# W2 read in runs of two rows, and a fifth transposed weight chunk kept in DRAM

### What is the reference?

```
B, DIM, C = 512, 512, 64 ; INTER = 128        # x: [B, DIM, C], W1: [C, INTER, DIM], W2: [C, DIM, INTER]
h = einsum('bdc,cid->bci', x, W1) + b1
h = relu((h - m1) * (g1 * rsqrt(v1 + 1e-5)) + be1)
y = einsum('bci,cdi->bcd', h, W2) + b2
y = (y - m2) * (g2 * rsqrt(v2 + 1e-5)) + be2
out = sigmoid(transpose(y, (0, 2, 1)))          # [B, DIM, C]
```

### What was edited?

W2 is loaded with each partition taking two neighbouring rows of a channel (a run of 1 KB where it was 512 B), by two transfers per lot, one for the even and one for the odd partitions. Even partitions hold one channel of a pair, odd ones the next. The transposed columns therefore come out in another order: ScalarE's copy into `wt` reads the bank with a step of two, VectorE's add reads its bank by (d, r, c), and the scales of layer 2 are put into the same order by one more copy. The second chunk of W2 joins `KEPT`: it is stored in four pieces in the first half, in the first tile of output chunk 1, and in the second half its lots, scalings, transposes and copies are replaced by four loads of a piece. The loads of chunk 2's first six lots go ahead of those four.

```diff
-    KEPT = [(0, 1), (0, 2), (0, 3), (1, 0)]
+    KEPT = [(0, 1), (0, 2), (0, 3), (1, 0), (1, 1)]
...
+                    rows = W2[c, bass.ts(j, P), :].rearrange("(pair two) (d r) i -> two d pair (r i)", two=2, r=2)
+                    for two in range(2):
+                        sp.dma_start(raw[home][two::2, :, :].rearrange("p (pair r) i -> p pair (r i)", r=2),
+                                     rows[two]).then_inc(raw_loaded[home], 16)
...
-                for k in range(2, CHUNKS):
-                    load_lots(half, 1, k, 0, LOTS)
+                if is_loaded(half, 1, 1):
+                    load_lots(half, 1, 2, 0, RAW + MORE)
+                    for p in range(PIECES):
+                        load_kept(1, 1, p)
+                    load_lots(half, 1, 2, RAW + MORE, LOTS)
+                else:
+                    load_lots(half, 1, 2, 0, LOTS)
+                load_lots(half, 1, 3, 0, LOTS)
...
                     def next_of_phase2(g):
-                        prep(half, 1, k + 1, g, prep_bank)
+                        if not is_loaded(half, 1, k + 1):
+                            prep(half, 1, k + 1, g, prep_bank)
...
+                made = banks[g % len(banks)][:, :]
+                place = wt[:, g * BANK:(g + 1) * BANK]
+                if phase == 1:
+                    made = made.rearrange("p (c r d two) -> p c two r d", c=GC // 2, r=2, two=2)
+                    place = place.rearrange("p (c two r d) -> p c two r d", c=GC // 2, r=2, two=2)
+                nc.scalar.activation(place, made, ACT.Copy).then_inc(prep_copied, 1)
...
-                output_tile(half, k, 0, nothing)
+                def keep_second(g):
+                    if (half, k) == (0, 1) and g % SPAN == SPAN - 1:
+                        store_kept(1, 1, g // SPAN)
+                output_tile(half, k, 0, keep_second)
...
-                    nc.vector.tensor_tensor(out_tile(half, k, t)[:, :, g * GC:(g + 1) * GC],
-                                            mm_bank[g % MM_BANKS][:, :].rearrange("p (c d) -> p d c", c=GC),
-                                            shifts[:, :, g * GC:(g + 1) * GC], ALU.add).then_inc(group_taken, 1)
+                    place = out_tile(half, k, t)[:, :, g * GC:(g + 1) * GC].rearrange("p (d r) c -> p d r c", r=2)
+                    shift = shifts[:, :, g * GC:(g + 1) * GC].rearrange("p (d r) c -> p d r c", r=2)
+                    nc.vector.tensor_tensor(place, mm_bank[g % MM_BANKS][:, :].rearrange(
+                        "p (c r d) -> p d r c", c=GC, r=2), shift, ALU.add).then_inc(group_taken, 1)
```

More of the change, by code:

```diff
@@ L99, in squeeze_expand_gate_kernel @@
         prm2 = [spread[:, k * E2:(k + 1) * E2] for k in range(7)]
-        scale1, shift1, scale2 = prm1[1], prm1[0], prm2[1]
+        scale1, shift1, scale2 = prm1[1], prm1[0], prm2[3]
         psum = [ctx.enter_context(nc.psum_tensor(f"bank{k}", [P, BANK], fp32)) for k in range(8)]
@@ L217, in squeeze_expand_gate_kernel @@
         homes = [lot_home(*lot) for lot in all_lots]
-        lot_uses = {lot: homes[:n + 1].count(homes[n]) for n, lot in enumerate(all_lots)}
+        lot_dmas = [2 if phase == 1 else 1 for _, phase, _, _ in all_lots]
+        lot_uses = {lot: sum(dmas for home, dmas in zip(homes[:n + 1], lot_dmas) if home == homes[n])
+                    for n, lot in enumerate(all_lots)}
         lot_before = {lot: next((all_lots[m] for m in range(n - 1, -1, -1) if homes[m] == homes[n]), None)
@@ L250, in load_lot @@
                     sp.wait_ge(prep_made, items(*before[:3], LOT * before[3] + LOT - 1))
-                if RAW <= home < RAW + MORE and (j - 1) * LOTS + q < RAW + MORE:
+                if RAW <= home < RAW + MORE and (before is None or before[:2] != (half, phase)):
                     if raw[home] is turned2:
@@ L257, in load_lot @@
                 c = slice(q * LOT * GC, (q + 1) * LOT * GC)
-                src = (W1[c, :, bass.ts(j, P)].rearrange("c i d -> i c d") if phase == 0 else
-                       W2[c, bass.ts(j, P), :].rearrange("c d i -> d c i"))
-                sp.dma_start(raw[home][:, :, :], src).then_inc(raw_loaded[home], 16)
+                if phase == 0:
+                    sp.dma_start(raw[home][:, :, :], W1[c, :, bass.ts(j, P)].rearrange("c i d -> i c d")
+                                 ).then_inc(raw_loaded[home], 16)
+                else:
[3 more added lines that the diff above has]
+                                     rows[two]).then_inc(raw_loaded[home], 16)
             load_x(0, 0, 0, 0)
@@ L380, in scale2 @@
                     pool.wait_ge(bn2_ready, 1)
-                scale_lot(half, 1, k, q, s2t[:, k, :, :].rearrange("p c two -> p (c two)")
+                scale_lot(half, 1, k, q, s2t[:, k, :, :].rearrange("p c r -> p (c r)")
                           [:, q * LOT * GC:(q + 1) * LOT * GC])
@@ L408, in _ @@
                             turn_rows(half, 1)
-                        scale2(half, k, q)
+                        if not is_loaded(half, 1, k):
+                            scale2(half, k, q)
                 if half < HALVES - 1:
@@ L568, in copy_prep @@
                         act.wait_ge(kept_stored[g // SPAN], 16 * (KEPT.index(tuple(kept)) + 1))
-                nc.scalar.activation(wt[:, g * BANK:(g + 1) * BANK], banks[g % len(banks)][:, :],
-                                     ACT.Copy).then_inc(prep_copied, 1)
+                made = banks[g % len(banks)][:, :]
[4 more added lines that the diff above has]
+                nc.scalar.activation(place, made, ACT.Copy).then_inc(prep_copied, 1)
             def store_kept(phase, j, p):
@@ L691, in next_of_phase2 @@
                 def next_of_phase2(g):
-                    act.wait_ge(group_made, products(half, 1, k, LAST_T, g))
-                    copy_prep(half, 1, k + 1, g, prep_bank)
+                    if not is_loaded(half, 1, k + 1):
+                        act.wait_ge(group_made, products(half, 1, k, LAST_T, g))
+                        copy_prep(half, 1, k + 1, g, prep_bank)
                 def first_of_next_half(g):
@@ L831, in layer2_step @@
                     step(nc.vector.tensor_tensor(b, b, g_, ALU.mult))
+                    step(nc.vector.tensor_copy(scale2.rearrange("p (r d two) -> p two d r", r=2, two=2),
+                                               g_.rearrange("p (two d r) -> p two d r", two=2, r=2)))
                 elif n == 9:
@@ L853, in _ @@
                     dve.wait_ge(bn_turned, 2)
-                    nc.vector.tensor_copy(s2t[:, :, :, :].rearrange("p k c two -> p two k c"),
+                    nc.vector.tensor_copy(s2t[:, :, :, :].rearrange("p k c r -> p r k c"),
                                           scale2_bank[:, 0:CHUNKS * C].rearrange(
-                                              "p (two k c) -> p two k c", k=CHUNKS, two=2)
+                                              "p (r k c) -> p r k c", k=CHUNKS, r=2)
                                           ).then_inc(bn2_ready, 1)
```

### Where does the old version spend its time?

The page is one execution under the profiler, slowest core; times in us unless marked ns, Lnnn a source line. Parts: engine busy times, 40 slices in busy tenths (PEclk is TensorE's granted clock), DMA queues, the critical chain, the costliest instruction groups (busy, mean ns, idle before and its releaser), DMA issues.

```text
span 704.7 us, 14737 instructions
## 1 busy us (share of the span) xinstructions
PE 664.2 (94%) x5892; PEld 656.6 (93%) x5892; DVE 489.6 (69%) x827; ACT 412.3 (58%) x612; POOL 411.5 (58%) x322
## 2 busy tenths in 40 slices
PE   2989999999999999999999999899999999999992
PEld 1989999999998999999998999899999999999992
DVE  2659877486565797888866555455568898698872
ACT  1546546546677776667664544344477666666662
POOL 1768788787799518162506787788888715271100
PEclk9999999999999999999999999999999999999997
DMA  9999998999949689999999889878694579998487
GB/s 322 295 276 347 336 353 300 377 348 310 337 171 334 206 312 350 331 360 351 345 411 370 313 324 418 323 289 334 229 376 154 181 240 362 358 355 318 204 334 294
DMA packets 125860, 221.07 MB, mean 314 GB/s; under 512 B 4768, under 2 KB 104800, under 8 KB 105312
## 3 DMA queue, kind: packets, MB, share of 16 engines
q1 hardware_dynamic: 114032, 136.13, 58.2%
q10 hardware_dynamic: 11760, 83.99, 29.8%
HBM read 136.09 MB, written 84.02 MB: 312 GB/s over the span
## 4 chain that ended last, share of the span: by engine, by line
PE 70%; DMA 13%; DVE 6%; POOL 4%; issue 3%; SPq 2%; ACT 1%; POOLq 0%; ACTq 0%; DVEq 0%
PE bank L464 26%; PE bank L478 23%; PE bank L426 13%; DMA raw<-L_rec_W 8%; PE bank L442 8%; DMA slot<-r_x 4%; DVE raw L733 2%; POOL raw L362 2%; DVE spread L758 2%; POOL packed L374 1%; DVE slot L775 1%; SPq L244 1%; DVE h L724 1%; DMA turned<-L_rec_W 1%; SPq L277 0%
## 5 line engine op out<-in xcount | busy, mean ns | idle before, releaser
L464 PE MATMUL bank<-turned,wt 128*128 128x128 f32 x2048 | 272.1, 276 | 2.6 <-ACT turned L559 1.9
L464 PEld LDWEIGHTS bank<-turned,wt 128*128 128x128 f32 x2048 | 249.3, 192 | 4.9 <-ACT turned L559 3.8
L478 PE MATMUL bank<-wt,h 128*128 128x128 f32 x2048 | 246.6, 275 | 1.2 <-DVE slot L775 1.2
L374 POOL COPY packed<-slot 128x512 f32<-128x512 f32 x168 | 196.2, 1173 | 87.5 <-PE bank L426 44.1
L478 PEld LDWEIGHTS bank<-wt,h 128*128 128x128 f32 x2048 | 237.2, 192 | 1.8 <-issue 1.2
L559 ACT ACTIVATE turned<-bank 128x512 f32<-128x512 f32 x256 | 152.1, 595 | 113.2 <-PE bank L426 113.1
L724 DVE TENSOR_TENSOR h<-bank,h 128x512 f32<-128x512 f32 x192 | 132.3, 690 | 107.9 <-PE bank L464 107.8
L775 DVE TENSOR_TENSOR slot<-bank,spread 128x512 f32<-128x512 f32 x224 | 152.7, 689 | 33.4 <-PE bank L478 24.9
L569 ACT ACTIVATE wt<-bank 128x512 f32<-128x512 f32 x192 | 113.5, 595 | 106.2 <-PE bank L442 98.8
L597 ACT ACTIVATE slot<-slot 128x1024 f32<-128x1024 f32 x112 | 115.1, 1052 | 44.5 <-DVE slot L775 44.2
L362 POOL TENSOR_TENSOR raw<-raw,s2t 128x1024 f32<-128x1024 f32 x40 | 75.5, 1901 | 85.4 <-DMA raw<-L_rec_W 85.4
(11 more groups left out here) (56 smaller groups left out, 184.5 us busy)
## 6 DMA issues: line engine op xcount, KB each, us to landing
slot<-r_x SPq DMA_DIRECT2D x64, 1024.0 KB, 10.3
out<-slot ACTq DMA_DIRECT2D x56, 1024.0 KB, 8.0
raw<-L_rec_W SPq DMA_DIRECT2D x68, 512.0 KB, 9.8
kept_w<-wt ACTq DMA_DIRECT2D x16, 1024.0 KB, 6.9
wt<-kept_w SPq DMA_DIRECT2D x16, 1024.0 KB, 4.9
out<-spread ACTq DMA_DIRECT2D x8, 1024.0 KB, 7.9
spread<-L_rec_W SPq DMA_DIRECT2D x12, 512.0 KB, 11.5
turned<-L_rec_W SPq DMA_DIRECT2D x8, 512.0 KB, 9.9
```

The costliest lines, as they stand in the source:

```text
L374: nc.gpsimd.tensor_copy(packed_of(half, j, t, g)[:, :, :], x_tile(half, t)[:, :, g * GC:(g + 1) * GC].rearrange("p d c -> p c d")).then_in ...
L464: mm = nc.tensor.matmul(mm_bank[g % MM_BANKS][:, c * P:(c + 1) * P], wt_c[:, g * GC + c, :], turned[g % 2][:, c, :], start=True, stop=True)
L478: mm = nc.tensor.matmul(mm_bank[g % MM_BANKS][:, c * P:(c + 1) * P], h[:, g * GC + c, t * P:(t + 1) * P], wt_c[:, g * GC + c, :], start=Tr ...
```

### How long did it take before?

| | |
|---|---|
| profiled execution | 706.53 us, span 704.7 us |
| PE (TensorE matmul) busy | 664.2 us, 94% |
| DVE (VectorE) busy | 489.6 us, 69% |
| ACT (ScalarE) busy | 412.3 us, 58% |
| POOL (GpSimd) busy | 411.5 us, 58% |
| chain that ended last | PE 70%, DMA 13%, DVE 6%, POOL 4% |
| DMA | 221.07 MB, mean 314 GB/s |
| granted TensorE clock | 0.993 of full speed |

### What did the forecast say?

TensorE was taken to bound the expand stages. From 710.0 us, 1.9 us for removed transposes and 1 us for TensorE's small waits gave 707.0 us, range 702.5 to 711.5.

### Faster or slower?

Run time stayed within half a per cent, up by 0.4%.

The changed kernel takes 711.78 us, the median of 22 runs (707.83 to 717.0), against 709.13 us for the kernel before over 22 runs (705.23 to 713.25). The ratio is 1.004, with a 95% interval of 1.0022 to 1.0059: slower by 0.4%. The prediction was 707.0 us, in a range of 702.5 to 711.5.

What follows compares the result with a forecast made beforehand.

Steps and rivals of the forecast that it cites:

- the longer runs: W2 loads: 3 us of DMA saved per chunk of 4.19 MB, 12 us over the first half's four chunks.
- the netting of DMA time: First half: 12 us saved on W2 against 10.5 us for the added store; DMA full, perhaps 1 us gained.
- The rival that was named: First half: copies of chunk 2's weights wait for the added store, TensorE held 11.8 us, 720 us; over 1% slower 0.06.
- The gain on TensorE: Second half's output chunk 0: 7.0 us of transposes leave TensorE; VectorE's adds and shuffles let 1.9 us show.
- The altered access patterns: Changed reads by ScalarE's copy and VectorE's add: priced at zero.
- The four loads of pieces: Second half: they start as the old weights are used up and have most of a tile to land.

### Why was the prediction wrong?

**The main cause.** The store of the added 4.19 MB in the first half costs about 9.9 us: without it, and all else as changed (the second half then loads another stored chunk in its place), the kernel takes 702.7 us (ratio to before 0.9900), with it 711.78 us (1.0040). That is more than the two gains of the change together, 4.7 us from the longer runs and 2.4 us from the chunk that need not be made again: 9.9 - 4.7 - 2.4 = 2.8 us, the measured loss. The three are differences along one row of kernels, so they must add up; the profiles bear them out on their own. There the first half's expand stage took 147.0 us before, 154.8 us in the changed kernel and 145.3 us without the store; the second half's took 137.2, 131.4 and 131.3 us.

**The step that failed** was the netting of DMA time: longer runs save 12 us over the first half's four chunks of W2, the store takes 10.5 us, DMA is full there, so little changes. The sizes are not what failed: by the profiles the longer runs saved 8 us of DMA time over those chunks and the store took 9 us, which also nets to almost nothing. But a sum over the stage is not what TensorE waits for. The stage has loads of weights that are asked for only when a buffer comes free, and they bind by when they land. Without the store, the two such loads that bind in output chunk 2 landed 8.2 us after they were asked for. With it, four pieces of 1 MB go out within 6 us, behind four output stores of 1 MB and some 5 us ahead of these loads. The same bytes, stored at the same place from a tensor that nobody waits for, gave 710.27 us. There the loads were asked for at 283.32, some 12 us before they were needed (TensorE ran dry at 297.5, and GpSimd's scaling in between takes 1.9 us); all four pieces were still under way, the first load took 16.8 us, and TensorE stood idle 4.6 us. From the first add of chunk 1's second tile to the first of chunk 2, 28.2 us passed, where 20.3 had. With the same bytes spread over the four chunks only one piece was under way at that point, the loads landed in 8.3 us although the DMA share ahead of them was 1.00 as well, that loss went, and the kernel took 705.53 us. So the backlog of stores ahead of these loads tells the two cases apart, and the DMA share does not. About 4.5 us of the store's price stayed, part of it where the second half's first loads wait.

The Trainium skill says on its page "DMA: Bandwidth & Descriptors" (Issuing engines are not separate DMA queues) that DMAs from different engines run on the same 16 DMA engines and interleave. The traces agree: a store issued by ScalarE doubled the landing time of a load issued by SyncE, 8.2 us to 16.8 us.

**The rival that was named** came true in its cost: the added bytes through a full DMA, 11.8 us, against 9.9 measured. Its time, 720 us, was too long mainly because it counted only 1.9 us of gain. Its mechanism was only half right. It had the copies of chunk 2's weights wait for the store. With that wait taken out and the bytes left, 7.3 us of the 9.9 stayed; the wait itself is worth 2.6 us, at the edge of what the intervals tell apart, and the loads are the larger part.

**The range** reached to 711.5 us, and that the time came out only 0.3 us above it is luck: a cost of 9.9 us that had been put at nothing stood against gains of 7.1 us where 2.9 had been forecast.

**The gain on TensorE was right in kind.** 7.0 us of transposes leave it, and only 1.9 us were forecast to show, since VectorE's adds and shuffles hold the tile. The trace shows 2.5 us at that place; by the timed runs loading the chunk on top of the longer runs saved 2.4 us (704.33 to 702.7 us), with intervals that overlap. VectorE was then the limit as said, at 1.245 us a group and not at 1.33: the 1.33 seen before had been TensorE's pace. What was not foreseen is that the two gains overlap. The second half's expand stage, 137.2 us before, took 133.9 us with the longer runs alone, 131.7 us with the chunk loaded and short runs, and 131.4 us with both.

**The longer runs were mis-sized.** They were priced at 3 us of DMA per chunk of W2, and 1 us of time. They save 2.0 us of DMA per chunk (410 to 396 us over seven chunks) and, alone, 4.7 us of time (704.33 us against 709.31). In the profile of that kernel 1.7 us of it lie in the first half's expand stage (145.3 us) and 3.3 us in the second half's. TensorE's waits there for lots (loads of eight channels of weights) scaled by GpSimd, 1.4 and 1.1 us in the profile before, are gone; the rest was not traced to its waits. Combined with the store the layout gains less: with the kept chunk and runs of 512 B the ratio was 1.0071, with long runs 1.0040, a difference of 2.2 us.

**The altered access patterns** were priced at zero, and that held: the add takes 694 ns where it took 689, ScalarE's copy 596 where it took 595. The four loads of pieces in the second half did not hold TensorE up; no wait for them stands among TensorE's waits.

**What stays open** is how much of the 9.9 us is the burst of four pieces and how much the bytes wherever they stand; 2.8 and 4.5 us are the readings, each good to some 2 us or worse, besides the 2.6 us of the copies' wait. Where in the stage a store of this size would be free was not tried. In the second half's squeeze stage every kernel with a part of the change has a profile 1.7 to 2.7 us longer than the one profile of before, most of it at one wait for x (TensorE idle 1.9 us before, 2.4 to 3.0 us after); why is not known.

### What carries over to other kernels?

Here a transfer added to a stage whose DMA is nearly full could not be netted against savings elsewhere in the stage. Look for the loads that are issued late because a buffer comes free late, and ask what their landing time becomes when the new bytes are queued in front of them; a full DMA share alone does not tell. A kept result is worth the smaller of what the bottleneck saves and what the next engine lets through (here 2.5 of 7.0 us), and it has to pay for its own store. When one part of a change gains and the other loses, time them apart: here the layout alone was 0.7% faster.

### What did the hardware show that was not expected?

A wait of TensorE can cost more than its own length. With the store's bytes in the way and no copy waiting, TensorE stood idle 4.61 us and then worked slower (its timeline):

```profile
296.43 1.06 PE L493 MATMUL bank<-wt,h 128*128 128x128 f32 x8
302.10 1.11 PE L457 MATMUL bank<-ident,raw 128*128 128x128 f32 x4 [4.61 <-POOL raw L376]
303.01 1.91 PE L493 MATMUL bank<-wt,h 128*128 128x128 f32 x8
304.71 1.06 PE L457 MATMUL bank<-ident,raw 128*128 128x128 f32 x4
305.57 1.84 PE L493 MATMUL bank<-wt,h 128*128 128x128 f32 x8
307.75 0.66 PE L457 MATMUL bank<-ident,raw 128*128 128x128 f32 x4 [0.34 <-POOL raw L376]
308.25 1.06 PE L493 MATMUL bank<-wt,h 128*128 128x128 f32 x8
```

The granted clock in windows of the same trace:

```profile
299.00:300.00 1.00, 0.00 (x0) 0.00 (x0) 0.00 (x0) 0.00 (x0) 0.00 (x0) 1.00 0.96 395
300.00:301.00 1.00, 0.00 (x0) 0.00 (x0) 0.00 (x0) 0.00 (x0) 0.85 (x1) 0.69 1.04 432
301.00:302.00 1.00, 0.00 (x0) 0.00 (x0) 0.00 (x0) 0.00 (x0) 1.00 (x1) 0.50 1.07 437
...
306.00:307.00 1.00, 1.00 (x6) 1.00 (x6) 0.30 (x1) 1.00 (x2) 1.00 (x1) 0.50 1.10 365
307.00:308.00 1.00, 0.66 (x5) 0.43 (x4) 0.55 (x1) 0.41 (x1) 1.00 (x2) 0.89 1.11 350
```

The clock fell from 1.00 to 0.50 of full speed (2.4 to 1.2 GHz) during the idle time and came back at about 307, TensorE having worked again from 302.10 on. Two groups of products took 1.91 and 1.84 us in place of 1.06, and two of transposes 1.11 and 1.06 in place of 0.60 to 0.66: together some 2.6 us (0.85 + 0.78 + 0.5 + 0.45), for a wait of 4.6. The two make 7.2 of the 7.9 us by which this chunk was longer than without the store (28.2 against 20.3). Not every wait has this price: after one of 1.93 us in the profile before, the granted clock stayed at 1.00 and the next group of products took 1.06 us. The Trainium skill's page "TensorE: Matmul & The Clock Gate" (The HAM clock gate) states that an idle TensorE is throttled to 1.2 GHz and that activity releases it; this trace agrees, with the granted 0.50 in the rows above.
